# A finishing pass one step earlier for the first job, one step later for the second; last block in the second job's buffers

## The diff under test

In each block from 9 on, job 0's norm moves from window 1 to 0, its transpose on PE from window 2 to 1, its split (`finish_hi`, `finish_lo`) and residual to window 2, its product to windows 2 and 3 of the same block, and its second half of `finish_out` to window 0 of the next. Job 1's product becomes three parts in window 1 and one in window 2, and both halves of its `finish_out` fall in its own block. The last block's own finishing becomes job 1 with number 8: its rows of x are loaded ahead into `xd`, its output is formed in `yd`, and its product follows job 0's last one; its last store is cut in two halves.

```diff
@@ -408,33 +408,37 @@
                     keep_rows(b - 1)
                     load_rows(b)
 
-                def attend_dma(b, other=None, load=None, store=True, n=P):
+                def attend_dma(b, other=None, more=None, store=True):
+                    if store:
+                        store_rows(b - 2, 0, b - 1 - LATER)
+                    if more is not None:
+                        sp.wait_ge(x_free[1], more)
+                        load_kept(more)
+                    sp.wait_ge(x_free[0], b - LATER)
+                    load_rows(b)
                     if other is not None:
                         store_rows(other, 1, other + 1)
-                    if load is not None:
-                        sp.wait_ge(x_free[1], load)
-                        load_kept(load)
-                    if store:
-                        store_rows(b - 2, 0, b - 1 - LATER)
-                    sp.wait_ge(x_free[0], b - LATER)
-                    load_rows(b, n)
 
                 with sp.Fori(1, LATER) as b:
                     build_dma(b)
                 build_dma(LATER)
                 load_kept(0)
-                attend_dma(LATER + 1, load=1, store=False)
+                attend_dma(LATER + 1, other=0, more=1, store=False)
                 with sp.Fori(LATER + 2, 2 * LATER) as b:
-                    attend_dma(b, other=b - LATER - 2, load=b - LATER)
-                attend_dma(2 * LATER, other=LATER - 2)
-                attend_dma(2 * LATER + 1, other=LATER - 1)
-                with sp.Fori(2 * LATER + 2, TILES - 1) as b:
+                    attend_dma(b, other=b - LATER - 1, more=b - LATER)
+                attend_dma(2 * LATER, other=LATER - 1)
+                sp.wait_ge(x_free[1], LATER)
+                sp.dma_start(xd[0:LAST, :], x[N - LAST:N, :]).then_inc(xd_loaded, 16)
+                with sp.Fori(2 * LATER + 1, TILES - 1) as b:
                     attend_dma(b)
-                attend_dma(TILES - 1, n=LAST)
+                store_rows(TILES - 3, 0, TILES - 2 - LATER)
                 store_rows(TILES - 2, 0, TILES - 1 - LATER)
-                store_rows(TILES - 1, 0, TILES - LATER, LAST)
-                sp.wait_ge(out_stored[0], 16 * (TILES - LATER))
-                sp.wait_ge(out_stored[1], 16 * LATER)
+                for j in range(2):
+                    cols = slice(512 * j, 512 * j + 512)
+                    sp.wait_ge(y_taken[1], 2 * LATER + j + 1)
+                    sp.dma_start(out[N - LAST:N, cols], ends_of[1][0:LAST, cols]).then_inc(out_stored[1], 16)
+                sp.wait_ge(out_stored[0], 16 * (TILES - 1 - LATER))
+                sp.wait_ge(out_stored[1], 16 * (LATER + 2))
             with sp.Else():
                 for sl in range(2):
                     for g in range(GROUPS):
@@ -882,8 +886,12 @@
             def finish_sum(f, end=False):
 
                 v.wait_ge(acc_taken, ENDQ + 1 if end else SPB * (f + 1))
-                v.wait_ge(xt_loaded, 16 * (f + 1))
-                nc.vector.tensor_tensor(xt[:, :], xt[:, :], osum[0][:, 0:D], ALU.add).then_inc(osum_free, 1)
+                if end:
+                    v.wait_ge(xd_loaded, 16 * (LATER + 1))
+                else:
+                    v.wait_ge(xt_loaded, 16 * (f + 1))
+                to = xd if end else xt
+                nc.vector.tensor_tensor(to[:, :], to[:, :], osum[0][:, 0:D], ALU.add).then_inc(osum_free, 1)
                 v.wait_ge(osum_free, f + 1)
 
             def finish_stats(k, n):
@@ -951,39 +959,50 @@
 
                 n, end = b - 1 - LATER, ENDQ % SPB
                 attend_window(b, 0)
+                finish_out(0, n - 1, 1)
                 finish_sum(b - 1)
                 finish_stats(0, n)
                 finish_norm(0, n)
                 attend_window(b, 1)
-                finish_out(0, n - 1, 0)
-                finish_out(0, n - 1, 1)
                 attend_window(b, end, end=True)
                 finish_lo(0, n)
+                invert_sums(ENDQ, end, True)
+                finish_sum(b, True)
+                finish_stats(1, LATER)
+                finish_norm(1, LATER)
                 finish_residual(0, n)
-
-            def attend_block(b, more=None, other=None, past=None, own=True):
+                finish_out(0, n, 0)
+                finish_lo(1, LATER)
+                finish_residual(1, LATER)
+                finish_out(0, n, 1)
+                finish_out(1, LATER, 0)
+                finish_out(1, LATER, 1)
+
+            def attend_block(b, more=None, other=None, own=True):
 
                 n = b - 1 - LATER
                 for s in range(SPB):
                     attend_window(b, s)
-                    if s == 0 and past is not None:
-                        finish_out(1, past, 1)
-                    if s in (1, 2) and own:
-                        finish_out(0, n - 1, s - 1)
                     if s == 0:
+                        if own:
+                            finish_out(0, n - 1, 1)
                         finish_sum(b - 1)
                         finish_stats(0, n)
+                        finish_norm(0, n)
                     if s == 1:
                         diag_er(b + 1)
-                        finish_norm(0, n)
                         if other is not None:
                             finish_lo(1, other)
                             finish_residual(1, other)
-                    if s == SPB - 1:
+                    if s == 2:
+                        finish_lo(0, n)
                         finish_residual(0, n)
-                        finish_lo(0, n)
                         if other is not None:
                             finish_out(1, other, 0)
+                    if s == 3:
+                        finish_out(0, n, 0)
+                        if other is not None:
+                            finish_out(1, other, 1)
                     if more is not None:
                         start_other(more, s)
 
@@ -1122,22 +1141,10 @@
                 build_block(LATER, picks=False, more=0)
                 attend_block(LATER + 1, more=1, other=0, own=False)
                 looped(LATER + 2, 2 * LATER, BOTH_LINKS,
-                       lambda b: attend_block(b, more=b - LATER, other=b - LATER - 1, past=b - LATER - 2))
-                attend_block(2 * LATER, other=LATER - 1, past=LATER - 2)
-                attend_block(2 * LATER + 1, past=LATER - 1)
-                looped(2 * LATER + 2, TILES - 1, BLOCK_LINKS, attend_block)
+                       lambda b: attend_block(b, more=b - LATER, other=b - LATER - 1))
+                attend_block(2 * LATER, other=LATER - 1)
+                looped(2 * LATER + 1, TILES - 1, BLOCK_LINKS, attend_block)
                 last_block(TILES - 1)
-                last = TILES - 1 - LATER
-                invert_sums(ENDQ, ENDQ % SPB, True)
-                finish_sum(TILES - 1, True)
-                finish_stats(0, last)
-                finish_norm(0, last)
-                finish_out(0, last - 1, 0)
-                finish_out(0, last - 1, 1)
-                finish_lo(0, last)
-                finish_residual(0, last)
-                finish_out(0, last, 0)
-                finish_out(0, last, 1)
             with v.Else():
                 step.n = linked
                 v.wait_ge(all_loaded, 48)
@@ -1336,9 +1343,9 @@
                         finish_h(1, other, (n, other))
                     if other is not None and s == 1:
                         finish_hi(1, other)
+                    if s == 1:
+                        finish_h(0, n, (n, others))
                     if s == 2:
-                        finish_h(0, n, (n, others))
-                    if s == SPB - 1:
                         finish_hi(0, n)
 
 
@@ -1384,8 +1391,8 @@
                     attend_block(b)
                 last_block(TILES - 1)
                 take_acc(ENDQ, ENDQ % SPB, None)
-                finish_h(0, TILES - 1 - LATER, (TILES - 1 - LATER, LATER))
-                finish_hi(0, TILES - 1 - LATER)
+                finish_h(1, LATER, (TILES - 1 - LATER, LATER))
+                finish_hi(1, LATER)
             with act.Else():
                 with act.Fori(0, WBLOCKS) as kb:
                     general_weights_hi(kb)
@@ -1578,15 +1585,17 @@
 
                 n, end = b - 1 - LATER, ENDQ % SPB
                 attend(SPB * b, 0)
-                for part in range(4):
-                    finish_product(0, n - 1, part)
                 attend(SPB * b + 1, 1)
                 finish_turn(0, n)
                 attend(SPB * b + end, end, start=C - ENDC)
+                for part in range(3):
+                    finish_product(0, n, part)
+                finish_turn(1, LATER)
+                finish_product(0, n, 3)
                 for part in range(4):
-                    finish_product(0, n, part)
-
-            def attend_block(b, other=None, own=True):
+                    finish_product(1, LATER, part)
+
+            def attend_block(b, other=None):
 
                 n = b - 1 - LATER
```

(22 more changed lines are left out.)

## The computation

```python
h = relu(layernorm(x))
z = einsum('ni,hif->nhf', h, W)                # projection
el, er = (z * a_l).sum(-1), (z * a_r).sum(-1)
e = leaky_relu(el[src] + er[dst], 0.2)         # edge scores
alpha = softmax of e over the edges of each dst
x = x + segment_sum(alpha[:, :, None] * z[src], dst)
h = relu(layernorm(x))
Wn = zeros((1024, 1024)).at[src, dst].add(edge_weight)
out = x + h @ Wn.T + bias
```

## Baseline

| what | value |
|---|---|
| median of 3 runs | 1302.28 us (1300.31 to 1304.47) |
| the profiled execution's own time | 1302.34 us |
| its span in the profile | 1300.4 us |
| PE busy | 1028.3 us, 79% |
| DVE busy | 1076.6 us, 83% |
| POOL busy | 728.3 us, 56% |
| DMA | 389.08 MB, mean 299 GB/s; gathers' queue 68.4% of the 16 engines' span |

### One profiled run, no edit

The page is one execution under the profiler, slowest core; times in us unless marked ns, Lnnn a source line. Parts: engine busy times, 40 slices in busy tenths (PEclk is TensorE's granted clock), DMA queues, the critical chain, the costliest instruction groups (busy, mean ns, idle before and its releaser), DMA issues.

```text
span 1300.4 us, 39214 instructions
## 1 busy us (share of the span) xinstructions
PE 1028.3 (79%) x15166; PEld 786.9 (61%) x15186; DVE 1076.6 (83%) x2515; ACT 493.4 (38%) x897; POOL 728.3 (56%) x728
## 2 busy tenths in 40 slices
PE   5999999927777878777776568888879888886686
PEld 2444444416666766666665457677667767775575
DVE  6888888758889878878887889898898898887872
ACT  4222222225757667666663221322222132222230
POOL 1010000057767677767677777777777777777720
PEclk9999999958989899898888789999999899988988
DMA  7232222179999999999999999999999999999940
GB/s 252 83 109 81 97 97 73 50 272 378 370 345 387 340 344 373 337 343 367 341 368 345 384 364 384 373 372 379 356 387 375 378 383 370 368 383 388 384 161 29
DMA packets 120145, 389.08 MB, mean 299 GB/s; under 512 B 22877, under 2 KB 26973, under 8 KB 120080
## 3 DMA queue, kind: packets, MB, share of 16 engines
q0 software_dynamic: 101616, 332.67, 68.4%
q1 hardware_dynamic: 18464, 55.52, 11.7%
HBM read 403.63 MB, written 24.75 MB: 329 GB/s over the span
## 4 chain that ended last, share of the span: by engine, by line
DVE 45%; PE 25%; issue 12%; DMA 8%; ACT 5%; POOL 2%; DVEq 1%; ACTq 0%; POOLq 0%
PE acc L1504 10%; DMA rows<-zrows,idxr 7%; PE acc L1422 7%; DVE work L842 5%; DVE work L797 5%; DVE er_e L801 5%; PE acc L1530 5%; ACT work L1305 3%; DVE stats L556 3%; PE tb L1422 2%; DVE work L600 2%; POOL rows L516 2%; DVE rs L572 2%; DVE hT_lo L592 2%; DVE work L779 2%
## 5 line engine op out<-in xcount | busy, mean ns | idle before, releaser
L516 POOL DMA_INDIRECT rows<-zrows,idxr x704 | 719.5, 1022 | 455.5 <-DMA zrows<-osum 196.3
L1530 PE MATMUL acc<-rows,work 128*32 128x257 bf16 (+1 forms) x11264 | 363.8, 292 | 123.0 <-DVE work L842 117.6
L1530 PEld LDWEIGHTS acc<-rows,work 128*32 128x32 bf16 x11264 | 319.3, 103 | 178.7 <-DVE work L842 92.2
L1504 PE MATMUL acc<-work 128*128 128x256 f32 x576 | 170.0, 462 | 84.5 <-DVE work L782 55.3
L842 DVE TENSOR_TENSOR work<-work,turn 128x768 bf16<-128x768 bf16 x235 | 210.2, 948 | 4.3 <-DVE turn L836 0.2
L1504 PEld LDWEIGHTS acc<-work 128*128 128x128 f32 x576 | 133.2, 236 | 117.3 <-DVE work L782 69.7
L1253 ACT ACTIVATE turn<-logit 128x36 f32<-128x36 f32 x79 | 16.0, 203 | 489.4 <-DVE logit L827 489.4
L1422 PE MATMUL acc<-rows,hT_hi 128*128 128x512 bf16 x620 | 189.3, 385 | 12.7 <-DVE er_t L600 5.0
L1263 ACT ACTIVATE osum<-acc,rden 32x256 f32<-32x256 f32 x316 | 147.3, 466 | 17.9 <-DVE rden L853 11.8
L797 DVE TENSOR_TENSOR work<-work,small 128x1152 f32<-128x1152 bf16 x79 | 106.9, 1354 | 37.8 <-PE small L1550 34.5
L1305 ACT ACTIVATE work<-iota_w,w_code 128x256 f32<-128x256 f16 x288 | 118.6, 496 | 51.7 <-PE acc L1504 51.3
(11 more groups left out here) (163 smaller groups left out, 1142.6 us busy)
## 6 DMA issues: line engine op xcount, KB each, us to landing
xt<-in_x SPq DMA_DIRECT2D x29, 512.0 KB, 3.7
rows<-zrows,idxr POOLq DMA_INDIRECT x704
zrows<-osum SPq DMA_DIRECT2D x19, 516.0 KB, 2.9
out<-yo SPq DMA_DIRECT2D x11, 512.0 KB
yo<-in_x SPq DMA_DIRECT2D x9, 512.0 KB
rows<-in_L_gnn_W SPq DMA_DIRECT2D x8, 512.0 KB, 8.9
x_d<-xt SPq DMA_DIRECT2D x8, 512.0 KB
xd<-x_d SPq DMA_DIRECT2D x8, 512.0 KB
```

What stands on the lines that cost most here:

```text
L516: pool.indirect_dma_start(rows[:, sl, c, :], None, zrows[:, :], bass.IndirectOffsetOnAxis(ap=idxr[:, sl, c:c + 1], axis=0), bounds_check=l ...
L1504: ins = mm(acc[0][:, HIGH * s:HIGH * (s + 1)], lows[:, c, :], codes[:, c, :], start=(c == 0), stop=(c == C - 1))
L1530: ins = mm(at[SUB * h:SUB * (h + 1), 0:n], spread[sl][:, c, 2 * h + t, :], z[:, z0:z0 + n], start=(c == start and t == 0 and lo == 0), sto ...
```

## A guess before measuring

It took gathers to bound most of the changed region, leaving blocks 9 to 18 within 3 us, and counted the tail forward to 1293 us, 7.5 us below the 1300.4 us span; predicted 1295 us, range 1288 to 1302.

## Timing with the edit

The edit cost 0.54% of the run time.

The changed kernel took 1309.55 us (median of 6 runs, 1307.44 to 1311.63) against 1302.47 us before (6 runs, 1300.31 to 1304.47). The ratio is 1.0054, 95% interval 1.0044 to 1.0065: 0.5% slower.

The account below looks back on a forecast made before the run.

Parts of the forecast that it names:

- the gathers set the pace: Blocks 9 to 18: DMA 0.98 busy at 369 GB/s limits them, so their time stays within 3 us.
- The change moves work, so its effect should be small: Blocks 9 to 18: bytes and DVE and PE work stay unchanged, only their place moves; time within 3 us.
- The way to the other side: Attends 2 and 3 late by 2 to 3 us, DMA queue dry 1.5 us a block; about 1307 us, slower chance 0.09.
- The tail: After the gathers end: earlier last attend, no wait for the x load, overlapped product; span 7.5 us shorter, ending at 1293.
- The last full attend: In the tail: ends some 2 us earlier, near 1257.5 us, as job 0's late product no longer precedes it.
- The add and store: End of the kernel, after the last product: 7 us, from about 1286 to 1293 us.
- The faster last product: Last product on PE: 10.59 us instead of 12.99 us, as PE has been kept busy.
- The load of xd: Last block's x rows, loaded ahead: removes the tail's wait and 5.04 us load; no cost was counted.

## Afterwards

### Why the prediction was wrong

The measured outcome first. The change made the kernel 0.5% slower, 1309.55 against 1302.47 us. Its main cause is a wait of DVE for two matmuls of PE. In blocks 9 to 16, where two jobs are finished beside the attention, DVE sets the pace: before, it was busy 273.3 of 304.5 us in blocks 10 to 15, and of the 5.2 us a block that it stood idle, 1.5 us or more was one wait, in `prepare` (DVE's step that readies the next window), for `small`, which the two matmuls of `spread_er` write. PE issues that spread behind window 2's product, and the change put three product parts there instead of two, behind an attend that itself follows three parts. The wait rose from 12.8 to 27.0 us over the eight blocks, and the blocks lengthened by 13.1 us. With the spread issued right behind window 2's attend, and nothing else altered, the changed kernel's eight blocks went from 415.3 to 401.6 us and the kernel to 1298.5 us; with one product part of 2.6 us more put ahead of the spread in the kernel before, the wait grew by 21.3 us, the eight blocks by 20.4 us, and the kernel took 1321.55 us.

This wait set the length of the blocks in both kernels as built. It is not all that the new order costs. With the spread issued early in both orders, the old one took 1291.68 us and the new one 1298.5 us: 6.8 us apart, nearly the 7.1 us of the change itself. A second limit, slots that come free later and rows that arrive later, lay just behind the first; the two overlap, so their costs do not add up.

Point by point:

- "Over most of the region that the change touches, the gathers set the pace", so blocks 9 to 18 take the same time, give or take 3 us. This step failed: they took 18.9 us more. The DMA share of 0.98 was read as proof that DMA is the limit, and DVE's 85% as slack. Both were read from 600 to 900 us, of which 138 us lie before block 9, which begins at 738.0 us; in blocks 10 to 15 DVE was 90% busy. The same bytes went through at 384 instead of 376 GB/s once DVE's wait was removed from the kernel before (1291.68 us, ratio 0.993), with the share at 1.00 and 1.01. The page of before had the sign: the group of line 797, 37.8 us of idle time, 34.5 of it until `PE small`. The Trainium skill, in "Perfetto Trace Analysis", section "Optimization Strategy", says to find the gaps on the engine that matters and the instruction whose semaphore ends them. The trace agrees that this is where the answer was: with that one gap removed from the changed kernel, blocks 9 to 16 were 13.7 us shorter.
- The change moves work, so its effect should be small. The amount did stay (DVE 273.3 and 273.4 us in blocks 10 to 15), but its order on PE is what another engine waits for. The Trainium skill, in "PSUM — Partial Sum Buffer", section "Engine vs sequencer instructions", has it that matmuls start and complete in program order. The trace agrees: `small` was written at 939.2 us, right behind 72 matmuls of product.
- The way to the other side that the prediction named was late attends (the products of weights and gathered rows), slots free late, and the DMA queue dry by 1.5 us a block, 1307 us in all. The size was close (13.1 us over eight blocks is 1.6 a block), but by luck: in the changed kernel DVE waited for `small` and never for rows in these blocks. The mechanism is real, though, as the second limit. With the spread early in both, the new order takes 401.6 us for the eight blocks and the old one 392.8 us, 1.1 us a block; POOL waited 43.8 instead of 31.1 us for slots and DVE 11.5 instead of 4.8 us for rows. In the changed kernel this was hidden behind the wait for `small`.
- The tail. The mechanism was right and the size too small: 7.5 us forecast, 10.2 us measured. The last full attend ended 23.0 us after the last block's first scores instead of 24.0, so 1 us earlier and not 2. From its end the forecast has 17.5 us to the start of the last product, 11 us for the product (worked out with 10.59) and 7 us for the add and the last store; measured were 16.3, 10.54 and 4.6 us. The add and store is the most mis-sized term: behind the add, the last store took 3.9 us with half of the columns, where the whole took 7.0 us before. The faster last product came as forecast: 10.54 us at a granted clock of 1.00, where it had taken 12.99 us at 0.82 behind an idle PE. With the new tail alone the kernel took 1295.35 us.
- The load of xd (the last block's rows of x) ahead of time was counted as free. It is not: with the new tail alone, blocks 17 and 18 took 3.4 us more, and the window of that load 3.3 us more. In the changed kernel they took 5.8 us more. The other 2.4 us are not settled; late gathers in the new order would fit, since with the spread moved the two blocks still took 101.2 us, but no run isolates them.

These stage times come from one profile each. Kernels that share an order of work agree: 402.2 and 402.3 us, 415.3 and 415.9 us, 401.6 and 403.2 us for blocks 9 to 16.

### What to carry to other kernels

Where two resources are both nearly full, a full DMA share does not say which one sets the pace; look for a short wait that comes back in every block on the busiest compute engine, and price a change by what it does to that wait. Before moving long work on an in-order engine, list the short instructions behind it on which another engine waits, and issue those first: here issuing two matmuls of about 1 us earlier was worth 10.4 us in the old order and 11.1 us in the new one. After such a wait is gone, measure both orders again: another limit may stand just behind it, as it did here with 6.8 us. A part of a change that pays by itself can be taken without the rest: the new tail alone brought the kernel from 1302.12 to 1295.35 us. It was not run together with the early spread in the old order.

### What the runs showed of the hardware

A small transfer can hold up large ones out of proportion. The 272 KB of `xd` are 68 rows; at the 376 GB/s of these blocks they should take 0.7 us, but the window that held the load was longer by 3.3 us (17.7 against 14.4, with the new tail alone), and with the load moved to another window of the changed kernel, that one grew from 12.8 to 17.6 us while the first fell from 20.1 to 15.7. The kernel before shows such a load by itself, of the same 68 rows, at the end, where no gathers run. It took 5.04 us, while the 512 KB loads of 128 rows in that kernel took 3.7 us on the median from issue to landing. These are the DMA lines of its stretch from 1263 to 1270 us, the first in 40 slices of tenths:

```profile
DMA  0000000000000211121241221122223120000400
q1 hardware_dynamic: 72, 0.28, 11.3%
```

11.3% of 16 engines for 7 us is 12.7 us of engine time, nearly all of it within about 3.5 us (20 slices of 0.175 us), so by this estimate, on the mean, between three and four of the 16 engines carried it. The Trainium skill, in "DMA: Bandwidth & Descriptors", section "Why a DMA increments its semaphore by 16 and not by 1", says that such a transfer uses the largest number of engines up to 16 that divides its outer size, which for 68 rows is 4. The trace agrees with that. No run here split the load differently, so that this is the reason for the 3.3 us is argued and not shown.

The granted clock differed with the order of the same work: in blocks 10 to 15 it was 0.96 before and 0.91 after, and with the spread early 0.97 in the old order and 0.93 in the new one. In block 12 after, the attend of window 1 came behind 8.60 us of idle PE and took 5.72 us at a mean granted clock of 0.72, while the one of window 2, behind busy PE, took 4.17 us at 1.00, the upper of the clock's two levels (2.4 GHz). The chain did not hang on the slower one, since the product behind that attend waited for DVE's split.
